# A chain of eight transformer layers on one core: four sums added in SBUF, early weights and inlined preparations in the second attention

## The chip, the cores and the metric

The kernel runs on one core of a Trainium2 chip. The metric is the device time of one execution in microseconds, as the median over the runs. TensorE (PE) multiplies; VectorE (DVE), ScalarE (ACT) and GpSimd (Pool) work on tiles in SBUF; SyncE (SP) issues most transfers. Each engine works through its own instructions in order and meets the others at semaphores.

## The reference

Four blocks, each an attention over a context of 77 rows and a feed-forward, act on x of 2 x 1024 rows of 256 numbers, all in float32. What the change touches is the end of the first block, the second attention, and the start of the second feed-forward (two layers of local attention):

```
x = x + L0_ffn(layernorm(x))               # 64 experts, 8 per row
# second attention, one head of 256:
q = layernorm(x) @ Wq + bq;  k = ctx @ Wk + bk;  v = ctx @ Wv + bv
s = where(key_mask, -inf-like, q @ k.T / 16)
x = x + softmax(s) @ v @ Wo + bo
x = x + L1_ffn(layernorm(x))               # two local layers
```

## The kernel before

The rows of x are 16 tiles of 128. A stage is a block: all engines meet at its start and at its end. Data of a stage sits in SBUF tensors of its scope; x itself (`k.x`, 128 x 16 x 256) stays in SBUF through stages.

*The end of the experts* (`narrow_experts`). Pool scatters the experts' outputs into four sums in DRAM, `sums[0..3]`, in turn; x was stored into `sums[0]` before, so that x after the layer is the total of the four. SP's last load of the stage is that of the last expert pair.

*The second attention* (`second_attention`). The context's keys and values are folded into the weights once: `fold` = Wq times the keys, `vw` = values times Wo, `crow` = bq times the keys plus the mask's addend, as one row. TensorE needs nine small and large loads for it (L2203), VectorE masks the result (L2087 to L2096). Then a loop of 16 tiles with `every_step`, which at step s calls each phase for tile s - lag. Per tile: statistics, aggregate and epsilon on VectorE (`stats`, `aggr`, `eps`), the power -1/2 on Pool, `norm`, two transposes on TensorE (`turn`), a copy (`copy_x`), the score matmuls (`score`: two parts of the row `crow`, four of `fold`), `maximum`, `exp`, `turn_p`, `copy_p`, `mix`, and `add` into x. x of a pair of tiles is loaded from `sums[0]` by SP, and Pool adds `sums[1]` to `sums[3]` onto it by accumulating transfers, one behind the other (L2063).

Between these, the same loop prepares the fourth attention in eight pairs of heads: at odd steps from 3 TensorE projects (`keys_values3`), at even steps from 4 it folds (`fold_queries3`, `fold_values3`); ScalarE copies the results (L2182, L2186) into two alternating buffers, and SP stores them to DRAM (L2046, L2049). A buffer is free again when its store is complete. In SP's order the loads for the third attention (`h.load`) and for the local layers (`local.load_first`, 5.4 MB) stand ahead of the first of these stores. `keep_warm` issues extra matmuls on zeros.

Behind the loop `prepare_heads` makes keys, values and split biases of the third attention, and stores them with seven small transfers. `norm_scales` is a block of its own that turns the statistics of x into mean and 1/deviation for the local layers. In `local_attention` VectorE norms the first tiles, clears some tiles and multiplies four tables; TensorE waits for all of it (`ready`) before its first transpose (L3200).

Of the kernel before, what the change touches and what calls it, by code (L numbers as in the profile page):

```python
# [141 lines left out]
def norm_scales(nc, k):  # L142


    old, runs = begin_stage(k)
    sc = Scope(k, k.ctx, f"n{k.stage}")
    aggregated, rooted = sc.sem("aggregated"), sc.sem("rooted")
    inverted = sc.sem("inverted")
    with nc.Block() as block:
        @block.sync  # L150
        def _(sp):
            for n0, n1 in runs:
                sp.sem_clear(range(n0, n1))

        @block.vector
        def _(dve):
            for t in range(T):
                nc.vector.bn_aggr(k.mv[:, t, :], k.stats[:, t, :]).then_inc(aggregated, 1)
            dve.wait_ge(aggregated, T)
            nc.vector.tensor_scalar(k.var[:, :], k.mv[:, :, 1], LN_EPS, None, ALU.add).then_inc(aggregated, 1)  # L160
            nc.vector.tensor_copy(k.mean[:, :], k.mv[:, :, 0]).then_inc(aggregated, 1)
            dve.wait_ge(rooted, 1)
            nc.vector.reciprocal(k.rstd[:, :], k.std[:, :]).then_inc(inverted, 1)
            dve.wait_ge(inverted, 1)

        @block.scalar
        def _(act):
            act.wait_ge(aggregated, T + 1)
            nc.scalar.activation(k.std[:, :], k.var[:, :], ACT.Sqrt).then_inc(rooted, 1)
    old.close()  # L170
# [1236 lines left out]
class Heads:  # L1407
# [3 lines left out]
    def __init__(self, k, d):  # L1411
# [6 lines left out]
        self.loaded, self.pattern_in, self.values_in, self.bo_in = s.lasting_sems("in", 4)  # L1418
# [10 lines left out]
    def prepare(self, s, wk, wv):  # L1429


        self.wk, self.wv = wk, wv
        self.bk, self.parity, self.bv, self.bo = s.sb("hbk", [P, DC]), s.sb("hparity", [P, 2]), s.sb("hbv", [1, D]), s.pair("hbo", [2, D])
        self.prepared = s.sem("hprepared")

    def load(self, sp, next_bo):
        d = self.d
        sp.dma_start(self.wk[:, :, :], d["wk"].rearrange("(c p) n -> p c n", p=P)).then_inc(self.prepared, 16)
        sp.dma_start(self.wv[:, :, :], d["wv"].rearrange("(c p) n -> p c n", p=P)).then_inc(self.prepared, 16)
        for t, n in ((self.bk, "bk"), (self.parity, "parity"), (self.bv, "bv")):  # L1440
            sp.dma_start(t[:, :], d[n]).then_inc(self.prepared, 16)
        for i, bo in enumerate((d["bo"], next_bo)):
            sp.dma_start(self.bo[0][i:i + 1, :], bo).then_inc(self.prepared, 16)
        sp.dma_start(self.values_dram, d["pattern"]).then_inc(self.pattern_in, 16)
        sp.dma_start(self.bq[:, :], d["bq"]).then_inc(self.loaded, 16)
# [7 lines left out]


def prepare_heads(nc, k, s, block, h, third, banks, one, kt, v, v_free):


    wk, wv, bk, bv, parity, bo = h.wk, h.wv, h.bk, h.bv, h.parity, h.bo
    bks, rest = s.sb("hbks", [P, DC]), s.sb("hrest", [2, D])
    parts = [s.sb(f"hpart{i}", [2, D], BF16) for i in range(3)]  # L1460
    k_ps, v_ps = banks
    scaled, kt_made, kt_copied, v_made, split = (s.sem("h" + n) for n in ("scaled", "ktmade", "ktcopied", "vmade", "split"))
    keys_made, v_copied = s.sem("hkeysmade"), s.sem("hvcopied")

    @block.sync
    def _(sp):
        sp.wait_ge(split, 5)
        for i in range(3):
            sp.dma_start(h.bo3[i:i + 1, :], parts[i][0:1, :]).then_inc(h.bo_in, 16)
            sp.dma_start(third.parts[i:i + 1, :], parts[i][1:2, :]).then_inc(h.bo_in, 16)  # L1470
        sp.wait_ge(v_copied, 1)
        sp.dma_start(h.v_dram, v[:, :, :]).then_inc(h.bo_in, 16)
        sp.wait_ge(h.bo_in, 112)

    @block.tensor
    def _(pe):
        pe.wait_ge(h.prepared, 112)
        for c in range(DC):
            for dc in range(DC):
                last = nc.tensor.matmul(k_ps[:, c * B * J:(c + 1) * B * J], wk[:, dc, c * P:(c + 1) * P], k.ctx_t[:, dc, :], start=dc == 0, stop=dc == DC - 1)  # L1480
        last.then_inc(kt_made, 1)
        for b in range(B):
            for dc in range(DC):
                nc.tensor.matmul(v_ps[0:J, b * D:(b + 1) * D], k.ctx_t[:, dc, b * J:(b + 1) * J], wv[:, dc, :], start=dc == 0, stop=False)
            last = nc.tensor.matmul(v_ps[0:J, b * D:(b + 1) * D], one[:, 0:J], bv[:, :], start=False, stop=True)
        last.then_inc(v_made, 1)

    @block.scalar
    def _(act):
        act.wait_ge(h.prepared, 112)  # L1490
        nc.scalar.mul(bks[:, :], bk[:, :], 1 / 4).then_inc(scaled, 1)
        act.wait_ge(scaled, 1)
        act.wait_ge(kt_made, 1)
        for c in range(DC):
            last = nc.scalar.activation(kt[:, c, :, :].rearrange("p b j -> p (b j)"), k_ps[:, c * B * J:(c + 1) * B * J], ACT.Identity,
                                        bias=bks[:, c:c + 1], scale=1 / 4)
        last.then_inc(kt_copied, 1)
        act.wait_ge(v_made, 1)
        act.wait_ge(*v_free)
        nc.scalar.copy(v[:, :, :].rearrange("p b d -> p (b d)"), v_ps[0:J, :]).then_inc(v_copied, 1)  # L1500

    @block.vector
    def _(dve):
        dve.wait_ge(h.prepared, 112)
        step = 0

        def then(ins):
            nonlocal step
            step += 1
            ins.then_inc(split, 1)  # L1510
            dve.wait_ge(split, step)
        then(nc.vector.tensor_copy(parts[0][:, :], bo[0][:, :]))
        then(nc.vector.tensor_tensor(rest[:, :], bo[0][:, :], parts[0][:, :], ALU.subtract))
        then(nc.vector.tensor_copy(parts[1][:, :], rest[:, :]))
        then(nc.vector.tensor_tensor(bo[1][:, :], rest[:, :], parts[1][:, :], ALU.subtract))
        then(nc.vector.tensor_copy(parts[2][:, :], bo[1][:, :]))
        dve.wait_ge(kt_copied, 1)
        for c in range(DC):
            for i in range(2):
                last = nc.vector.tensor_scalar(h.keys[:, c, :, i, :], kt[:, c, :, :], parity[:, i:i + 1], None, ALU.mult)  # L1520
        last.then_inc(keys_made, 1)
        dve.wait_ge(keys_made, 1)
        dve.wait_ge(v_copied, 1)


def head_attention(nc, k, name, d):
# [9 lines left out]
    with ExitStack() as ctx:  # L1536
# [38 lines left out]
        with nc.Block() as block:  # L1575
# [252 lines left out]
            @block.tensor  # L1828
            def _(pe):
                pe.wait_ge(h.loaded, 64)  # L1830
                pe.wait_ge(h.bo_in, 112)
                pe.wait_ge(ahead.router_in, 16 * ahead.router_n)
                pe.wait_ge(started, 1)

# [1916 lines left out]
```

## Time and profile before

| | us |
|---|---|
| median of 3 runs | 2460.49 (2446.01 to 2460.51) |
| profiled execution | 2466.53 |
| its span, first to last instruction | 2464.7 |
| TensorE busy | 2142.2 (87%) |
| VectorE busy | 1115.8 (45%) |
| ScalarE busy | 951.2 (39%) |
| Pool busy | 672.1 (27%) |

All times in the rows below count from the first instruction of the profiled execution. A row of the timeline gives start, duration, engine, line, operation and tiles, and in brackets how long the engine was idle before and what released it. PEld is the load of weights into TensorE, which overlaps PE.

### The profile page before, as it was taken

The numbers are of one execution on the slowest core, as the hardware profiler recorded it, in microseconds if no ns is written. First come the engines' busy times: TensorE is split into PE (matmuls) and PEld (weight loads), VectorE is DVE, ScalarE is ACT, GpSimd is POOL, SyncE is SP. The second block draws the span as 40 slices with busy tenths as digits, with TensorE's granted clock in tenths as the row PEclk, the third lists the DMA queues.
The fourth block names the chain that finished last, engine by engine and source line by source line (L and its number), as shares of the span: only waits on it lengthen the run. The fifth ranks groups of instructions, "written<-read, shape, count | busy, mean of one in ns | idle before, by whom it ended". The sixth has DMA issues, their size and how long they took to land. (4 is left out here: it accounts for less than half of the span.)

```text
span 2464.7 us, 38229 instructions
## 1 busy us (share of the span) xinstructions
PE 2142.2 (87%) x12428; PEld 1607.7 (65%) x12428; DVE 1115.8 (45%) x4004; ACT 951.2 (39%) x3088; POOL 672.1 (27%) x582
## 2 busy tenths in 40 slices
PE   5998799656699989989998968879999599779998
PEld 3775478534477745566774556767888377579998
DVE  3686244223577743267763335541222255513332
ACT  2653132123466642166662124422222266323332
POOL 3177556531122210022221001231222212312332
PEclk7997799868899989999999979859999799889999
DMA  9201299794470020100000062011111531182221
GB/s 344 112 30 31 91 315 344 190 236 132 158 283 10 10 60 1 35 7 10 10 10 3 1 242 84 27 37 37 31 33 27 187 102 40 49 313 47 36 35 18
DMA packets 153604, 232.11 MB, mean 94 GB/s; under 512 B 36443, under 2 KB 121328, under 8 KB 152498
## 3 DMA queue, kind: packets, MB, share of 16 engines
q1 hardware_dynamic: 112322, 175.25, 20.6%
q0 software_dynamic: 41088, 54.43, 10.2%
q8 instruction: 103, 1.69, 0.3%
q14 instruction: 91, 0.75, 0.1%
HBM read 142.79 MB, written 101.04 MB: 99 GB/s over the span
## 5 line engine op out<-in xcount | busy, mean ns | idle before, releaser
L3012 POOL TENSOR_TENSOR la_invnorm<-la_clamped,all_minushalf 128x16 f32<-128x16 f32 x32 | 92.9, 2902 | 463.0 <-DVE la_clamped L3079 463.0
L2636 ACT ACTIVATE m3e_ht<-m3e_h_bank,m3w_b 128x128 f32<-128x128 f32 x312 | 89.1, 369 | 187.1 <-PE m3e_h_bank L2609 187.1
L3161 ACT ACTIVATE la_probs<-la_probs,la_nb,la_invnorm 128x256 f32<-128x256 f32 x256 | 150.1, 590 | 5.1 <-DVE la_nb L3101 5.1
L2609 PE MATMUL m3e_h_bank<-m3e_xt,m3e_w 128*128 128x128 f32 x1248 | 147.8, 277 | 0.0
L2609 PEld LDWEIGHTS m3e_h_bank<-m3e_xt,m3e_w 128*128 128x128 f32 x1248 | 144.6, 194 | 0.1
L2581 POOL DMA_INDIRECT out<-m3e_y,m3e_dest x39 | 81.5, 2091 | 224.8 <-DVE m3e_y L2681 217.6
L2620 PE MATMUL m3e_y_bank<-m3w_w,m3e_ht 128*128 x624 | 141.0, 379 | 0.0
L888 POOL DMA_INDIRECT m_xbuf<-m0w_rows,m0w_slots x128 | 128.4, 1003 | 37.7 <-issue 34.6
L2800 ACT ACTIVATE m2e_ht<-m2e_h_bank,m2w_b 128x270 f32<-128x270 f32 x128 | 62.3, 487 | 179.7 <-PE m2e_h_bank L2765 179.7
L2620 PEld LDWEIGHTS m3e_y_bank<-m3w_w,m3e_ht 128*128 128x128 f32 x624 | 115.7, 190 | 14.1
L2740 POOL DMA_INDIRECT m_sum<-m2e_y,m2e_dest x48 | 70.2, 1463 | 200.1 <-DVE m2e_y L2848 194.6
L2765 PE MATMUL m2e_h_bank<-m2e_xt,m2w_w 128*128 128x270 f32 x512 | 122.3, 397 | 0.0
L2392 POOL DMA_INDIRECT m_sum<-m0e_y,m0e_dest x64 | 99.2, 1549 | 83.7 <-DVE m0e_y L2501 47.8
L2775 PE MATMUL m2e_y_bank<-m2e_ht,m2w_w 128*128 128x270 f32 x512 | 119.3, 391 | 0.0
L3096 DVE CUSTOM_DVE_ANT_0 la_probs<-la_score_bank,lo_shut 128x256 f32<-128x256 f32 x256 | 98.0, 420 | 33.9 <-PE la_score_bank L3237 33.9
L2765 PEld LDWEIGHTS m2e_h_bank<-m2e_xt,m2w_w 128*128 128x128 f32 x512 | 97.4, 193 | 19.4
L2775 PEld LDWEIGHTS m2e_y_bank<-m2e_ht,m2w_w 128*128 128x128 f32 x512 | 96.0, 190 | 18.3
L3353 DVE SCALAR_TENSOR_TENSOR lf_hidt<-lf_a_bank,lo_b,lf_gelu 128x512 f32<-128x512 f32 (+1 forms) x48 | 36.0, 750 | 155.5 <-ACT lf_gelu L3409 155.5
L2648 DVE COPY m3e_xt<-m3e_turned_bank 128x256 f32<-128x256 f32 x39 | 16.6, 425 | 177.9 <-PE m3e_turned_bank L2594 177.9
L3453 PE MATMUL lf_y_bank<-lo_w,lf_hidt 128*128 128x256 f32 (+1 forms) x384 | 94.6, 389 | 0.0
L2417 PE MATMUL m0e_gu_bank<-m0e_xt,m0w_wgu 128*128 128x128 f32 x768 | 92.9, 278 | 0.0
L2417 PEld LDWEIGHTS m0e_gu_bank<-m0e_xt,m0w_wgu 128*128 128x128 f32 x768 | 90.0, 195 | 0.6 <-issue 0.6
(490 smaller groups left out, 4880.3 us busy)
## 6 DMA issues: line engine op xcount, KB each, us to landing
m0w_wgu<-in_m_gu SPq DMA_DIRECT2D x32, 768.0 KB, 10.3
m_xbuf<-all_zeros SPq DMA_DIRECT2D x38, 528.0 KB, 6.3
m3e_w<-in_m_w SPq DMA_DIRECT2D x17, 1024.0 KB, 7.4
m2w_w<-in_m_w SPq DMA_DIRECT2D x16, 1024.0 KB, 12.8
m0e_wd<-in_m_down SPq DMA_DIRECT2D x32, 384.0 KB, 11.1
m_xbuf<-all_zeros POOLq DMA_DIRECT2D x16, 576.0 KB, 19.1
m0w_xb<-m_xbuf SPq DMA_DIRECT2D x32, 288.0 KB, 8.3
m_sum<-all_zeros POOLq DMA_DIRECT2D x16, 512.0 KB, 39.2
```

The source lines that it names most:

```text
L888: nc.gpsimd.indirect_dma_start(k.slot_buffers[m.name][0][:, :], bass.IndirectOffsetOnAxis(ahead.slots[:, t, i:i + 1], 0), ahead.rows[t % R ...
L2392: nc.gpsimd.indirect_dma_start(sums[j][:, :], bass.IndirectOffsetOnAxis(dest[q % NY][:, i:i + 1], 0), y[q % NY][:, i, :], None, bounds_che ...
L2417: last = nc.tensor.matmul(gu_ps[u][:, i * 512 + j * P:i * 512 + (j + 1) * P], wgu[q % NG][:, i * DC + c, j * P:(j + 1) * P], xt[u][:, c, i ...
L2609: last = nc.tensor.matmul(h_ps[t % 2][half][:, i * R:(i + 1) * R], w1[t % NW][:, c, f0:f0 + P], xt[t % 2][:, c, :], start=c == 0, stop=c = ...
L2620: last = nc.tensor.matmul(y_ps[t % 2][0:R, 0:D], h_t[t % 2][:, c, :], ahead.w2[:, bass.ts(e, 1), c, :].rearrange("p o f -> p (o f)"), star ...
L2636: last = nc.scalar.activation(h_t[t % 2][:, 4 * half + i, :], h_ps[t % 2][half][:, i * R:(i + 1) * R], m.act, bias=ahead.b1[:, bass.ds(e * ...
L2765: last = nc.tensor.matmul(h_ps[n % 3][:, 0:N], ahead.w1[:, h // 2, c, f * P:(f + 1) * P], xt[h % 2][:, c, :], start=c == 0, stop=c == DC - 1)
L2775: last = nc.tensor.matmul(y_ps[c][:, 0:N], ahead.w2[:, h // 2, f, c * P:(c + 1) * P], h_t[h % 2][:, f, :], start=f == 0, stop=f == HC - 1)
L3012: nc.gpsimd.tensor_tensor(inv_norm[t % 2][:, :], clamped[t % 2][:, :], k.minus_half[:, :], ALU.pow).then_inc(powered.sem, 1)
L3096: last = nc.vector.tensor_tensor_reduce(probs[u][:, hh, :], score_ps[j][:, i * 2 * P:(i + 1) * 2 * P], lo.shut[:, int(t % TB == 0), :], 1. ...
L3161: last = nc.scalar.activation(probs[u][:, hh, :], probs[u][:, hh, :], ACT.Exp, bias=nb[u][:, hh:hh + 1], scale=inv_norm[u][:, hh:hh + 1], ...
L3453: last = nc.tensor.matmul(y_ps[t % 2][:, 0:D], hid_t[g % 2][0:n, c, j * P:(j + 1) * P], w2[0:n, c, :], start=c == 0, stop=c == whole)
```

## The change

*Sums.* x of a pair is loaded by SP with four plain transfers: `sums[0]` into `k.x`, the others into parts of `local.shifted`, a tile that the local layers use later, with two buffers. Pool adds the third and fourth, VectorE the second and then Pool's result.

*Weights.* The eight loads of weights and biases of the second attention are issued by SP at the end of the experts' block, into tiles 6 to 15 of `k.x`, which x itself does not need until later.

*Mask.* `crow` becomes 128 equal rows, made with bq broadcast over 128 columns; it is added on VectorE by the instruction that finds the maximum, and no longer by matmuls. A negate stands between the maximum and `exp`.

*Order on VectorE.* `norm` comes first in a step, and statistics of the next tile at its end.

*Inlined.* The preparation of heads is done in steps 2 (TensorE, ScalarE) and 3 (VectorE) of the loop with buffers of its own, and its stores by SP behind the second folded store. The statistics for the local layers are finished tile by tile in the loop (aggregate, epsilon, power on Pool); `norm_scales` is gone. `local.load_first` stands behind the third folded store and the last load of x.

*Local layers.* Two clears move from VectorE to Pool, and TensorE's first transpose waits for two small clears and these two, no longer for the tables.

```diff
 # narrow_experts, SP, behind the last load
+                sp.wait_ge(r.ahead.x_stored, 16 * (T // 2))
+                load_second_weights(k, sp)
 # second_attention, SP
 def load_x(p):
+    if p >= 2:
+        sp.wait_ge(x_summed, p - 1)
     sp.dma_start(k.x[:, 2 * p:2 * p + 2, :], of_tokens(sums[0], p)).then_inc(x_in[p], 16)
+    for i in range(1, 4):
+        sp.dma_start(addends(p, i), of_tokens(sums[i], p)).then_inc(x_in[p], 16)
...
+ for i in range(4):
+     sp.wait_ge(summed[i], 16 * (M0.ntiles // 4))
+ load_x(0); (mask); load_x(1)
+ h.load(...); (wk3, wv3, wq3, wo3); load_x(2)
+ sp.wait_ge(vw_made, 1); sp.wait_ge(folded, 1)
+ load_x(3); load_x(4); h.load_rest(sp); store3(0); load_x(5); store3(1)
+ (six stores of the split biases, one of the values); load_x(6); store3(2); load_x(7)
+ local.load_first(sp)
+ for i in range(3, A3_PAIRS):
+     store3(i)
 # Pool
-  pool.dma_start(k.x[:, 2 * p:2 * p + 2, :], of_tokens(sums[i], p), accum_op=ALU.add)
+  def sum_half(p):
+      pool.wait_ge(x_in[p], 64)
+      nc.gpsimd.tensor_tensor(addends(p, 2), addends(p, 2), addends(p, 3), ALU.add)
+  every_step(T, (-1, lambda t: t % 2 == 0 and sum_half(t // 2)), (3, power_next), (-1, power))
 # VectorE
+  nc.vector.tensor_copy(bq_wide[:, :, :], bq.unsqueeze(2).broadcast_to([P, DC, P])).then_inc(ready, 1)
+  def sum_x(p):
+      nc.vector.tensor_tensor(x, x, addends(p, 1), ALU.add)
+      nc.vector.tensor_tensor(x, x, addends(p, 2), ALU.add)
-  nc.vector.tensor_reduce(mx[t % 2][:, :], score_ps[:, 0:J], AX, ALU.max, negate=True)
+  nc.vector.tensor_tensor_reduce(probs[t % 2][:, :], score_ps[:, 0:J], crow[1][:, t // TB, :], 1.0, SHUT,
+                                 ALU.add, ALU.max, accum_out=mx[t % 2][:, 0:1])
+  nc.vector.tensor_scalar(nmx[t % 2][:, :], mx[t % 2][:, :], -1.0, None, ALU.mult)
-  every_step(T, (0, stats), (2, invert), (0, aggr), (1, maximum), (0, eps), (3, add), (3, add_stats), (0, norm))
+  every_step(T, (0, norm), (1, maximum), (1, negate), (2, invert), (3, add), (3, next_stats), (3, next_aggr),
+             (-1, lambda t: t % 2 == 0 and sum_x(t // 2)), (-1, stats), (3, next_eps), (-1, aggr), (-1, eps), (1, keep_heads))
 # TensorE
-  nc.tensor.matmul(score_ps[:, 0:J], one[:, :], crow[1][:, b, :], start=True, stop=False)
+  if step == HEAD_STEP:
+      project_heads()
 # local_attention
-                nc.vector.memset(k_t[1][:, :, :], 0.0).then_inc(ready, 1)
-                nc.vector.memset(v[2][:, :], 0.0).then_inc(ready, 1)
+                nc.gpsimd.memset(k_t[1][:, :, :], 0.0).then_inc(cleared, 1)
+                nc.gpsimd.memset(v[2][:, :], 0.0).then_inc(cleared, 1)
-                pe.wait_ge(ready, 8 + (2 if l == 0 else 0))
+                pe.wait_ge(ready, 2)
+                pe.wait_ge(cleared, 2)
 # local_layers
-    norm_scales(nc, k)
```

## Rows read from the trace of the kernel before

**Rows 1.** Waits, 455 to 660 us: waiter and releaser; total, times, longest.
```profile
PE a_fa_bank L2208 <- DMA a_keys<-in_a_mask: 19.8, 1, 19.8
...
DVE a_st L2100 <- DMA all_x<-m_sum: 22.4, 2, 18.4
...
ACT a_a3fold L2182 <- DMA a_dram_vw<-a_a3vw: 13.2, 1, 13.2
...
SPq L2356 <- PEq L2356: 31.0, 1, 31.0
```

**Rows 2.** Timeline, start of the second attention.
```profile
487.67 1.39 PE L2208 MATMUL a_fa_bank<-all_ctxt,a_wk 128*128 128x154 f32 x4 [19.80 <-DMA a_keys<-in_a_mask]
...
495.16 0.30 DVE L2096 TENSOR_TENSOR a_crow<-a_crow,a_addend 1x154 f32<-1x154 f32 x1
...
496.84 0.65 PE L2221 MATMUL a_out_bank<-a_bo,a_one 1*77 1x256 f32 x2
...
515.82 0.69 PE L2229 MATMUL a_turned_bank<-all_ident,a_xn 128*128 128x128 f32 x2 [18.33 <-DVE a_xn L2114]
```

**Rows 3.** Timeline, loop: one pair of steps and the last score.
```profile
586.71 0.44 PE L2239 MATMUL a_score_bank<-a_crow,a_one 1*128 1x77 f32 x2 [1.44 <-ACT a_xnt L2156]
...
590.82 0.44 PE L2239 MATMUL a_score_bank<-a_crow,a_one 1*128 1x77 f32 x2
...
593.41 0.44 PE L2229 MATMUL a_turned_bank<-all_ident,a_xn 128*128 128x128 f32 x2 [0.72 <-DVE a_xn L2114]
...
596.74 0.49 PE L2239 MATMUL a_score_bank<-a_crow,a_one 1*128 1x77 f32 x2 [1.44 <-ACT a_xnt L2156]
...
611.77 0.44 PE L2239 MATMUL a_score_bank<-a_crow,a_one 1*128 1x77 f32 x2
```

**Rows 4.** VectorE's groups, 480 to 640 us: busy us, mean ns, idle before.
```profile
L2132 DVE SCALAR_TENSOR_TENSOR all_x<-a_out_bank,a_inv,all_x 128x256 f32<-128x256 f32 x16 | 7.6, 477 | 2.6 <-PE a_out_bank L2256 2.6
L2136 DVE BATCH_NORM_STATS2 all_stats<-all_x 128x6 f32<-128x256 f32 x16 | 6.8, 427 | 0.5
...
L2121 DVE TENSOR_REDUCE a_mx<-a_score_bank 128x1 f32<-128x77 f32 x16 | 3.8, 237 | 61.5 <-PE a_score_bank L2241 61.5
...
L2108 DVE TENSOR_SCALAR a_ve<-a_mv 128x1 f32<-128x1 f32 x16 | 2.3, 145 | 0.0
...
L3043 DVE TENSOR_TENSOR lo_cosk<-lo_cosk,lo_scales 128x512 f32<-128x512 f32 x1 | 0.7, 673 | 0.0
```

**Rows 5.** Pool's groups, whole span: same columns.
```profile
L3012 POOL TENSOR_TENSOR la_invnorm<-la_clamped,all_minushalf 128x16 f32<-128x16 f32 x32 | 92.9, 2902 | 463.0 <-DVE la_clamped L3079 463.0
...
L3017 POOL COPY la_spread<-la_inv 128x512 f32<-128x512 f32 x32 | 19.5, 610 | 19.0 <-DVE la_inv L3107 19.0
...
L2067 POOL TENSOR_TENSOR a_rstd<-a_ve,all_minushalf 128x1 f32<-128x1 f32 x16 | 8.8, 549 | 70.0 <-DVE a_ve L2108 70.0
```

**Rows 6.** DMA queues, 500 to 530 us: packets, MB, share of 16 engines.
```profile
q0 software_dynamic: 2448, 2.36, 51.6%
q1 hardware_dynamic: 2351, 4.09, 39.8%
```

**Rows 7.** Timeline, behind the loop.
```profile
618.40 0.26 DVE L1512 CAST a_hpart<-a_hbo 2x256 bf16<-2x256 f32 x1
...
621.04 1.32 PE L1480 MATMUL a_fa_bank<-all_ctxt,a_wk 128*128 128x154 f32 x8 [1.51 <-ACT a_a3vw L2186]
...
623.23 0.93 DVE L1520 TENSOR_SCALAR a2h_keys<-a_kt,a_hparity 128x154 f32<-128x154 f32 x4 [3.04 <-ACT a_kt L1495]
...
624.00 0.56 SPq L1469 DMA_DIRECT2D a2h_bo<-a_hpart  x1
...
625.44 0.58 ACT L1500 COPY a_a3vw<-a_fv_bank 77x512 f32<-77x512 f32 x1 [2.32 <-PE a_fv_bank L1485]
...
632.78 0.74 DVE L3029 TENSOR_SCALAR lo_y<-all_x,all_mean,all_rstd 128x256 f32<-128x256 f32 x2 [1.09 <-PEq L149]
...
637.32 0.66 PE L3200 MATMUL la_c_bank<-all_ident,lo_y 128*128 128x128 f32 x2 [11.92 <-DVE lo_sink L3043]
```

More of the change, by code:

```diff
@@ L139, in begin_stage, with second_weights, load_second_weights @@
     return old, runs
[L142 to L170, printed above, removed]
+def second_weights(k):
+    wide = [k.x[:, 8 + 2 * i:10 + 2 * i, :] for i in range(4)]
+    narrow = [k.x[:, 7, DC * i:DC * (i + 1)] for i in range(3)]
+    return (*wide, *narrow, k.x[0:1, 6, :])
+def load_second_weights(k, sp):
+    d = k.second_inputs
+    for t, n in zip(second_weights(k), ("wk", "wv", "wq", "wo", "bk", "bv", "bq", "bo")):
+        sp.dma_start(t, d[n].rearrange("(c p) n -> p c n", p=P) if n in ("wk", "wv") else d[n]).then_inc(k.second_in, 16)
 class Attention:
@@ L1452, in place_values @@
             sp.dma_start(self.values_dram[p:p + rows, :, c, e0:e0 + 16], self.v_dram[j:j + rows, :, 16 * head:16 * head + 16]).then_inc(self.values_in, 16)
[L1455 to L1523, printed above, removed]
@@ new lines, in keep_heads, with then @@
+                def keep_heads(t):
+                    if t != HEAD_STEP:
+                        return
+                    step = 0
+                    def then(ins):
+                        nonlocal step
+                        step += 1
+                        ins.then_inc(h_split, 1)
+                        dve.wait_ge(h_split, step)
+                    dve.wait_ge(heads_in, 112)
+                    then(nc.vector.tensor_copy(hparts[0][:, :], hbo[0][:, :]))
+                    then(nc.vector.tensor_tensor(hrest[:, :], hbo[0][:, :], hparts[0][:, :], ALU.subtract))
+                    then(nc.vector.tensor_copy(hparts[1][:, :], hrest[:, :]))
+                    then(nc.vector.tensor_tensor(hbo[1][:, :], hrest[:, :], hparts[1][:, :], ALU.subtract))
+                    then(nc.vector.tensor_copy(hparts[2][:, :], hbo[1][:, :]))
+                    dve.wait_ge(h_keys_copied, 1)
+                    for c in range(DC):
+                        for i in range(2):
+                            last = nc.vector.tensor_scalar(h.keys[:, c, :, i, :], kt[:, c, :].rearrange("p (b j) -> p b j", b=B), parity[:, i:i + 1], None, ALU.mult)
+                    last.then_inc(h_kept, 1)
@@ L2220, in _ @@
                         nc.tensor.matmul(out_ps[0:J, b * D:(b + 1) * D], vt[:, i, b * J:(b + 1) * J], wo[:, i, :], start=i == 0, stop=False)
-                    last = nc.tensor.matmul(out_ps[0:J, b * D:(b + 1) * D], one[:, 0:J], bo[:, :], start=False, stop=True)
+                    last = nc.tensor.matmul(out_ps[0:J, b * D:(b + 1) * D], one[:, 0:J], bo, start=False, stop=True)
                 last.then_inc(vw_made, 1)
@@ L2305, in _ @@
                         turn_p(step - 2)
+                    if step == HEAD_STEP:
+                        project_heads()
                     if projects(step):
@@ L3476, in local_layers @@
     for l in range(2):
-        old, runs = begin_stage(k) if l else (ExitStack(), [])
+        old, runs = begin_stage(k)
         shifted_in = sems.sems(f"shifted{l}", 4)
```

252 lines of the change are left out of this document (149 added, 103 removed).

## The prediction

> **What bounds the kernel now.** I read the page first: TensorE is busy for 87% of the span, but between 479 and 637 us, in the second attention and the hand-over to the local layers, it is not. So I read the waits of that stretch, then its timeline engine by engine, then the groups that price each operation, then the DMA queues.
>
> The waits [rows 1] show four places. TensorE's first matmul of the stage sits 19.8 us, until the last small load (the mask) has landed. VectorE sits 18.4 us for the first statistics, until the x of the first pair of tiles has been loaded and had three more sums accumulated into it by DMA. ScalarE sits 13.2 us at a copy of folded weights, because the store that frees its buffer is queued on SP behind the loads of the local layers. And SP itself waits 31.0 us at the end of the expert stage with nothing to do.
>
> The timeline gives the ends [rows 2]: preparation by TensorE runs from 487.67 to 497.49 (9.8 us), the mask is done at 495.46, and the first transpose, turn(0), starts at 515.82 after 18.3 us of waiting. In the loop [rows 3], score of one odd tile starts at 586.71, the next at 590.82, the next at 596.74: 4.11 us for a step with a projection, 5.92 for a step with a fold, 10.03 a pair. From turn(0) to score(15) at 611.77 it takes 95.95 us. Behind it [rows 7] come the preparation of the heads, seven small stores, the block for the statistics, and VectorE's first operation of the local layers at 632.78; TensorE's first is at 637.32.
>
> **The change part by part.**
>
> *Start.* The eight weight loads are issued where SP now waits 31.0 us [rows 1], about 1 MB, so they lie beside the end of the experts. They need a price if that cover is gone: 2.9 us per MB (below). TensorE then waits only for the broadcast copy of bq, 256 columns on VectorE, which I put at 0.3 us from the 0.43 of a 256-column statistic [rows 4]. It starts at about 480.3, and 9.8 us later, at 490.1, turn(0) is free to go. The other path is x: four loads of 256 KB each. The DMA queues between 500 and 530 us [rows 6] show the accumulating queue taking 51.6% of 30 us for 2.36 MB, 6.6 us per MB, and the plain one 39.8% for 4.09 MB, 2.9 us per MB. So 1 MB costs 2.9 to 6.6 us; with issue I take 6, landing at 485.5. Pool adds two of the four (128x512). The trace has no such add: below, Pool copies 128x512 in 0.61 us; above, its power takes 2.90 us for 16 columns and 0.55 for one, 0.157 us per column, which would be 80 us [rows 5]. An add is nearest to the copy, with one more input: I take 1.2. Then VectorE's second add 0.67, statistics 0.43 and two small ones of 0.15, the mask about 1.0, norm 0.4 [rows 2, 4]: norm(0) is done at about 489.8. Both paths meet at 490.2. Gain 515.82 - 490.2 = 25.6; by the bounds 22 to 27.
>
> On the Pool add, the Trainium skill, GPSIMD Engine Reference, section "3.1 Elementwise — side-by-side cycle accounting", speaks against giving Pool such work: an add of 2048 fp32 columns took it 4497 ns, 1.96 times VectorE's. Scaled to 512 columns that is an estimate of 1.1 us, and by it the sum would be the same. No row of before shows this add.
>
> *The loop.* A step loses the mask's rank-one matmuls (0.44 at 586.71 [rows 3]), and norm moves ahead of maximum, with the statistics of the next tile a step earlier. It gains VectorE work: a negate, statistics' aggregate and epsilon, and two adds every second step. An odd step on TensorE is 4.11 - 0.44 = 3.7. On VectorE, counted from the end of the score at 0.7: maximum 0.24, negate 0.15, invert 0.15, add 0.48, statistics 0.43, aggregate 0.15, two adds of 0.67, statistics 0.43, three small ones of 0.15: 3.8 in all, to 4.5. Pool then does two powers of 0.55, the first of which overlaps VectorE [rows 4, 5]: 5.35; norm 0.41: turn of the even tile at 5.85. TensorE would have been there 1.45 after the even score (593.41 less its wait of 0.72, less 0.44, from 590.82 [rows 3]), at 5.15, so VectorE sets it, 0.7 late. From there to the next score it takes 3.33 today (593.41 to 596.74), and 0.5 more because maximum and add now stand behind norm: 3.85. A pair is 9.7 against 10.03: hardly shorter; VectorE becomes the bound of every second step.
>
> The preparation of the heads moves into steps 2 and 3. On TensorE it costs 621.04 to 625.4, 4.4 us, and ScalarE's copy 0.58 stands ahead of the next x; on VectorE the split chain is 618.40 to 620.19, 1.8, and the keys 0.93 [rows 7]. Ramp: turn(0) to score(0) 1.0; step 1 4.0; step 2 4.4 + 0.6 + 1.25 = 6.25; steps 3 and 4 as a pair behind the chain: 0.7 + 3.8 + 2.7 + 0.45 + 3.85 = 11.5, and 1 for the third pair of x. (Its load stands behind 6.5 MB on SP, 7.5 at 2.9 us per MB: it lands at 479.5 + 22 + 2 = 503.5, and is wanted then.) Five pairs 48.5, one odd step 3.7.
>
> SP's order: loads of x wait for buffers two pairs back and stand behind the stores of steps 4, 6 and 8, always some four steps ahead of their use, so they are hidden. But the loads of the local layers (5.4 MB) now stand ahead of the fourth store, so that the copy of step 14 waits for them instead of the copy of step 8. Issued at about 537 behind 1 MB of x, they are through at 537 + 6.4 * 2.9 = 556 if nothing holds them, and the copy is due at 559.5: the stall is between 0 and the 13.2 of [rows 1]. I take 5, since the same loads took longer than their bytes before. With 2 for whatever else the ramp loses the loop is 1.0 + 4.0 + 6.25 + 12.5 + 48.5 + 3.7 + 5 + 2 = 83. Gain 95.95 - 83 = 13. By the bounds (stall 0 to 13, pair 9.3 to 10.9): -4 to 21.
>
> On the loads of x the Trainium skill, DMA: Bandwidth & Descriptors, section "Issuing engines are not separate DMA queues", says that transfers of any issuing engine run on the same 16 DMA engines, so that a move from Pool's queue to SP's brings no bandwidth. By it alone x would still cost 6.6 us per MB, which is the first rival below.
>
> *Tail.* After score(15) at 611.77 SP is through with its last store at 624.0 [rows 7]; the split, the seven small stores, the heads' matmuls and the block for the statistics are gone, and VectorE starts 1.1 after, as after a block today. 632.78 - 611.77 = 21.0 becomes 13.3: gain 7.7 (6 to 8.5).
>
> *Prologue of the local layers.* TensorE's first operation there waits for two memsets and four table products on VectorE, of which lo_sink is the last [rows 7]. Now it waits for two memsets of 128x512 on Pool, between 0 and the 0.61 of a copy each [rows 5]; I take 0.5. In the first layer 637.32 becomes 632.78 + 0.75 + 0.55 = 634.1: 3.2. In the second, where no two norms (0.8) stand ahead of it, I take 2.4. The table products stay, beside the first projection. Gain 5.6 (2 to 6).
>
> Sum: 25.6 + 13 + 7.7 + 5.6 = 51.9. The profiled execution took 2466.53, so 2414.6; it lies 6.0 above the median of the runs, 2460.49, so 2408.6 for the median. The bounds of the terms add to 26 and 62.5, so 2434 to 2398; the runs of before spread 14.5 downward, which I allow half of at the low end: 2392.
>
> **Rivals.** *Loads set the pace.* If plain loads of x cost what accumulating ones do, x of the first tile is 2.4 late beyond what I took, the third pair comes at 479.5 + 3 * 6.6 + 4.5 * 2.9 = 512.4, 9 late, and the stall at step 14 grows by some 5: gain 35, 2425. Against it: 4.09 MB on the plain queue at 2.9. *The stall comes back and VectorE is dearer than counted.* Stall 13, pair 10.9: 8 and 6 us less, and 2 in the ramp: gain 36, 2424. For it: the chain has nine dependent operations, each with a wait that I gave nothing. *Little remains*, within 1%: both of these together with a start that saves only the 7.4 us of the weights. Against it: 18.4 us of the first x come from a chain of four transfers that no longer exists. *The early weights do not come early*, because the expert loads hold the queue: then TensorE starts at 487.67 as now, gain 44; against it, 31 us of cover. *Slower: Pool's add.* Pool has one add and four powers a pair, X + 2.2; it sets the pair from X = 7.5 us on, each us more costs 8, and the gain is gone at X = 14; over 1% slower from 17. At the 80 us of the power's rate it would be hundreds. Against it: the 0.61 of a copy of the same size.
>
> **Numbers.** Forecast as worked out (gain 43 to 65) 0.70, loads set the pace 0.09, stall and VectorE 0.09, little remains 0.08, Pool's add 0.04. (The weights' rival is inside the first.) A change under 1%, 24.6 us, cannot be told from none here. Faster by over 1% is the first three less a little, 0.87; within 1% 0.09; slower 0.04. The range 2392 to 2434 takes in the first three; the tails and the last two are left out, about 2 in 10.
>
> **What would show it.** Right: the first matmul of the stage at about 480, turn(0) near 490; no wait of VectorE for x beyond a microsecond after the first; pairs of 9.7 with turn waiting for norm in even steps; one wait of ScalarE for a store at step 14 of 0 to 10 us; local layers starting near 586. Wrong: Pool's add over 2 us, a wait of the adds for x at steps 3 or 5, pairs over 10.5, or the stretch from the first local operation on longer than before.

## The result and the profile after

The changed kernel takes 2408.12 us (median of 10 runs, 2399.58 to 2412.59), the kernel before 2458.04 in the same comparison (10 runs, 2446.01 to 2466.57): a ratio of 0.9795, 95% interval 0.9773 to 0.9816, so 45 to 56 us less. The forecast was 2408.6. Its profiled execution took 2411.77 us with a span of 2410.0, 54.8 us less than the profiled one of before; the two lie 3.7 and 8.5 above their medians.

Timeline of the kernel after, start of the stage, beside [rows 2] (first Pool's last scatter of the experts; its row of before stands in the next fence):

```profile
467.77 1.54 POOL L2399 DMA_INDIRECT m_sum<-m0e_y,m0e_dest  x1 [0.30 <-issue]
...
474.99 4.45 PE L2199 MATMUL a_fa_bank<-all_ctxt,all_x 128*128 128x154 f32 x16 [12.37 <-DVE a_bqwide L2009]
...
482.19 1.26 POOL L1989 TENSOR_TENSOR lo_shifted<-lo_shifted 128x512 f32<-128x512 f32 x1 [12.88 <-DMA lo_shifted<-m_sum]
483.20 0.35 DVE L2011 TENSOR_SCALAR a_factor<-a_keys 128x154 f32<-128x154 uint8 x1 [8.36 <-DMA a_keys<-in_a_mask]
...
483.62 0.68 DVE L2017 TENSOR_TENSOR all_x<-all_x,lo_shifted 128x512 f32<-128x512 f32 x1
...
486.09 0.65 PE L2212 MATMUL a_out_bank<-all_x,a_one 1*77 1x256 f32 x2
...
487.32 0.44 PE L2220 MATMUL a_turned_bank<-all_ident,a_xn 128*128 128x128 f32 x2 [0.57 <-DVE a_xn L2038]
```

```profile
472.82 1.55 POOL L2392 DMA_INDIRECT m_sum<-m0e_y,m0e_dest  x1 [0.30 <-issue]
```

From the last scatter to turn(0) it takes 19.55 us, 43.0 before. The 18.4 us in which VectorE waited for x [rows 1] are gone. Preparation on TensorE takes 11.75 us (474.99 to 486.74), not 9.8, but it does not end last: turn(0) waits another 0.57 us for VectorE's norm. VectorE's own path is held by two loads: x has landed at 482.19, when Pool's add starts, and the mask's load, which stands ahead of the sums in VectorE's order, only at 483.20.

The same in the loop, beside [rows 3]: the preparation of the heads in step 2, a pair of steps, the last ones, and the first operations of the local layers, beside [rows 7]:

```profile
492.30 2.26 PE L2251 MATMUL a_fa_bank<-all_ctxt,a_hwk 128*128 128x154 f32 x8
494.35 1.91 PE L2255 MATMUL a_fv_bank<-a_hwv,all_ctxt 128*77 128x256 f32 x4
...
500.24 0.69 PE L2220 MATMUL a_turned_bank<-all_ident,a_xn 128*128 128x128 f32 x2
...
524.69 1.13 PE L2230 MATMUL a_score_bank<-a_fold,a_xnt 128*128 128x77 f32 x4 [1.43 <-ACT a_xnt L2135]
...
529.47 0.56 PE L2230 MATMUL a_score_bank<-a_fold,a_xnt 128*128 128x77 f32 x4
...
530.48 0.41 DVE L2038 TENSOR_SCALAR a_xn<-all_x,a_mv,a_rstd 128x256 f32<-128x256 f32 x1 [0.83 <-POOL a_rstd L1993]
...
533.89 1.26 POOL L1989 TENSOR_TENSOR lo_shifted<-lo_shifted 128x512 f32<-128x512 f32 x1
533.97 1.34 DVE L2038 TENSOR_SCALAR a_xn<-all_x,a_mv,a_rstd 128x256 f32<-128x256 f32 x1 [0.83 <-POOL a_rstd L1993]
...
567.76 0.86 ACT L2171 COPY a_a3fold<-a_fa_bank 128x154 f32<-128x154 f32 x4 [4.23 <-DMA a_dram_vw<-a_a3vw]
...
575.94 0.57 PE L2230 MATMUL a_score_bank<-a_fold,a_xnt 128*128 128x77 f32 x4
...
589.33 0.74 DVE L3038 TENSOR_SCALAR lo_y<-all_x,all_mv,all_rstd 128x256 f32<-128x256 f32 x2 [6.43 <-remote]
...
590.22 0.66 PE L3208 MATMUL la_c_bank<-all_ident,lo_y 128*128 128x128 f32 x2 [6.69 <-DVE lo_shifted L3047]
```

The heads hold TensorE for 8 us, eight matmuls taking 2.26 us where [rows 7] have 1.32. The scores start at 524.69, 529.47 and 535.01: 4.78 and 5.54 us, a pair of 10.3. ScalarE's wait for a store stands at step 14, 4.2 us against 13.2. A norm takes 0.41 us, and 1.34 where Pool's add begins just ahead of it (6 of the 16).

The granted clock (columns: us, then busy time with count of PE, PEld, DVE, ACT and POOL, then PEclk, DMA share, GB/s), while the heads run in the kernel after:

```profile
490.00:500.00 10.00, 9.29 (x27) 5.66 (x27) 4.24 (x18) 2.18 (x9) 1.10 (x2) 0.52 1.04 397
```

TensorE is busy for 9.29 of 10 us at 0.52, about its lower level of 1.2 GHz; just before, from 487 to 491 us, it had waited 0.55 to 1.1 us ahead of each transpose and score.

Term by term, in the times of the two profiles:

| term | forecast | measured | from |
|---|---|---|---|
| start | 25.6 | 23.5 | scatter to turn(0), 43.0 to 19.55 |
| loop | 13 | 7.3 | turn(0) to score(15), 95.95 to 88.6 |
| tail | 7.7 | 7.6 | score(15) to VectorE's local start, 21.0 to 13.4 |
| prologues | 5.6 | 6.7 | VectorE's start to first transpose 4.54 to 0.89 and 4.97 to 2.23, together 6.4; behind the first tiles 3.6 and 3.2 |
| sum | 51.9 | 45.1 | |

The prologues are read where the difference of the two profiles has settled. In the first layer 1.0 us of the 3.65 is lost again in the first projections, which run longer in the kernel after, but by the second tile VectorE's operations lie 47.0 us apart, 3.6 more than its start of the layers did (632.78 and 589.33), before and after:

```profile
662.42 1.28 DVE L3076 TENSOR_REDUCE la_ss<-la_squares 128x8 f32<-128x512 f32 x2 [2.46 <-ACT la_squares L3170]
```

```profile
615.41 1.28 DVE L3083 TENSOR_REDUCE la_ss<-la_squares 128x8 f32<-128x512 f32 x2
```

The second layer's rows, before and after:

```profile
1034.19 0.42 DVE L3358 TENSOR_TENSOR lo_y<-lo_y,lf_y_bank 128x256 f32<-128x256 f32 x1 [2.56 <-PE lf_y_bank L3453]
...
1039.16 0.66 PE L3200 MATMUL la_c_bank<-all_ident,lo_y 128*128 128x128 f32 x2 [5.00 <-DVE lo_sink L3043]
...
1060.39 0.69 DVE L3064 TENSOR_TENSOR la_cosed<-la_q_bank,lo_cosq 128x512 f32<-128x512 f32 x1 [1.04 <-PE la_q_bank L3213]
```

```profile
986.24 0.42 DVE L3366 TENSOR_TENSOR lo_y<-lo_y,lf_y_bank 128x256 f32<-128x256 f32 x1 [2.56 <-PE lf_y_bank L3461]
...
988.47 0.41 PE L3208 MATMUL la_c_bank<-all_ident,lo_y 128*128 128x128 f32 x2 [2.27 <-DVE lo_cosq L3050]
...
1009.26 0.69 DVE L3071 TENSOR_TENSOR la_cosed<-la_q_bank,lo_cosq 128x512 f32<-128x512 f32 x1 [0.41 <-PE la_q_bank L3221]
```

VectorE's rows are 47.95 us apart at the end of the first layer, and 51.13 behind the first tile of the second: 3.2.

54.8 less 45.1 leaves 9.6 us (by the unrounded numbers) in stretches whose code is the same or nearly so: 5.0 ahead of the stage (the last scatter at 472.82 and 467.77), 4.9 in the third attention, where TensorE was busy 5.3 us less for the same work, at a granted clock of 0.78 against 0.76; what is left nearly cancels (columns as above, first before, then after):

```profile
1436.70:1687.90 251.20, 193.90 (x1247) 163.01 (x1248) 109.79 (x569) 95.84 (x330) 43.86 (x49) 0.76 0.29 99
```

```profile
1387.00:1633.30 246.30, 188.61 (x1248) 158.11 (x1249) 109.71 (x569) 95.46 (x330) 43.83 (x49) 0.78 0.29 101
```

In the experiments below the last scatter starts between 465.9 and 471.7 us, with the code ahead of it unchanged in all but three (late_weights, and the matmuls in warm_start and best), so some us come and go there; the third attention, too, moves by some us between profiles. Whole times are therefore good to about 5 us between experiments; stretches of the trace are finer, and I read those.

### The profile page after: what moved, and what is told of

It reads as the page before. It is cut to its first block and busy times, and to the rows that moved or that the text cites. A ratio compares the mean times of both kernels' runs of the same rounds, so it can differ in the third digit from the quotient of the medians.

```text
span 2410.0 us, 38243 instructions
## 1 busy us (share of the span) xinstructions
PE 2134.0 (89%) x12396; PEld 1601.3 (66%) x12396; DVE 1137.9 (47%) x4062; ACT 947.9 (39%) x3085; POOL 662.3 (27%) x586
```

## The experiments

All start from the kernel after. "Stretch" is from Pool's last scatter to the first local transpose: 164.5 us before, 122.45 after.

| run | median us | ratio to before [95%] | stretch |
|---|---|---|---|
| warm_loop | 2406.57 | 0.9790 [0.9752, 0.9829] | 120.2 |
| vector_add | 2409.40 | 0.9790 [0.9752, 0.9829] | 121.2 |
| warm_sums | 2404.51 | 0.9781 [0.9740, 0.9822] | 114.2 |
| x_first | 2407.55 | 0.9792 [0.9756, 0.9828] | 116.5 |
| dma_sums | 2466.48 | 1.0042 [1.0020, 1.0063] | 182.6 |
| dma_sums_ahead | 2427.37 | 0.9867 [0.9837, 0.9896] | 134.8 |
| late_weights | 2408.39 | 0.9789 [0.9758, 0.9820] | 122.6 |
| heads_back | 2412.85 | 0.9802 [0.9762, 0.9842] | 120.0 |
| warm_start | 2410.17 | 0.9801 [0.9773, 0.9829] | 118.7 |
| x_half_spread | 2395.36 | 0.9741 [0.9701, 0.9780] | 104.7 |
| best | 2400.93 | 0.9763 [0.9739, 0.9787] | 107.5 |
| ramp | 2396.53 | 0.9750 [0.9723, 0.9778] | 104.0 |

**What sets a pair of steps: warm_loop, vector_add, warm_sums, x_first.**

```diff
+                        pe.wait_ge(fold3_copied, (step - 4) // 2 + 1)
+                        for _ in range(4):   # behind fold_values3
+                            nc.tensor.matmul(fa_ps[1][:, 0:4 * P], none[:, :], ...)
```

> Edit of the kernel after: behind fold_values3 of every even step TensorE does four more dummy matmuls (bf16, 128x512, about 0.3 us each) while it would wait 1.43 us for ScalarE's copy of x. Question: pairs in the loop took 10.3 us, not 9.7. Theory A (VectorE's chain from the odd score to the norm of the next even tile sets the pair; TensorE's lower clock counts only in that the score itself takes 1.14 instead of 0.56): pair 10.3 -> 9.85, the turn of the even steps waits about 1 us for norm instead of 0.26; some 2.7 us less in all. Theory B (TensorE at its lower clock sets the pair, an odd step of 4.78 instead of 3.7): pair 9.2, turn waits no longer than now; some 6.5 us less. If the matmuls do not keep the clock up, nothing changes.

Timeline of warm_loop, TensorE:

```profile
533.59 0.67 PE L2230 MATMUL a_score_bank<-a_fold,a_xnt 128*128 128x77 f32 x4 [0.47 <-ACT a_xnt L2135]
...
536.78 0.56 PE L2230 MATMUL a_score_bank<-a_fold,a_xnt 128*128 128x77 f32 x4
...
539.39 0.44 PE L2220 MATMUL a_turned_bank<-all_ident,a_xn 128*128 128x128 f32 x2 [1.21 <-DVE a_xn L2038]
...
543.45 0.67 PE L2230 MATMUL a_score_bank<-a_fold,a_xnt 128*128 128x77 f32 x4 [0.47 <-ACT a_xnt L2135]
```

The odd step fell from 4.78 to 3.19, and the even one grew to 6.67: a pair of 9.86, as theory A has it (9.85), with the turn waiting 1.21 us for norm. TensorE's clock is real in the odd step, but VectorE takes it back.

```diff
-                every_step(T, (-1, lambda t: t % 2 == 0 and sum_half(t // 2)), (3, power_next), (-1, power))
+                every_step(T, (3, power_next), (-1, power))          # Pool
+                    nc.vector.tensor_tensor(addends(p, 2), addends(p, 2), addends(p, 3), ALU.add)   # in sum_x
```

> Edit of the kernel after: VectorE does all three adds of a pair of tiles, Pool none. Theory A (VectorE's chain sets the pair): the chain is 0.69 us longer, pair 10.3 -> 11.0, turn waits about 0.95 for norm; against that the norm of odd tiles takes 0.41 again instead of 1.34, worth about 0.9 once at step 1; 3 us more in all. Theory B (TensorE's clock sets it): pair stays within 0.3 of 10.3. My forecast's side question: the start is not changed by more than 0.5, since the preparation on TensorE ends after the sums.

Timeline of vector_add, TensorE: a pair at the lower and one at the full clock.

```profile
513.57 1.13 PE L2230 MATMUL a_score_bank<-a_fold,a_xnt 128*128 128x77 f32 x4 [1.44 <-ACT a_xnt L2135]
...
518.34 0.56 PE L2230 MATMUL a_score_bank<-a_fold,a_xnt 128*128 128x77 f32 x4
...
524.61 0.67 PE L2230 MATMUL a_score_bank<-a_fold,a_xnt 128*128 128x77 f32 x4 [1.44 <-ACT a_xnt L2135]
...
527.80 0.56 PE L2230 MATMUL a_score_bank<-a_fold,a_xnt 128*128 128x77 f32 x4
...
535.19 0.67 PE L2230 MATMUL a_score_bank<-a_fold,a_xnt 128*128 128x77 f32 x4 [1.44 <-ACT a_xnt L2135]
```

11.04 us for the pair with the slow scores (10.32 in the kernel after) and 10.58 for the other (9.86 in warm_loop): the added 0.69 shows as 0.72 in both. That VectorE's chain sets the pair is shown at both clocks; theory B falls. The stretch did not grow by the 3 us that I expected, as steps 1 and 2 were shorter here (10.4 against 13.3); the granted clock from 490 to 500 us was 0.68, against 0.52 in the kernel after. turn(0) came 19.9 us after the last scatter, against 19.55: the start did not move.

```diff
-                (3, next_aggr), (-1, lambda t: t % 2 == 0 and sum_x(t // 2)), (-1, stats), ...
+                every_step(T, (0, norm), (-1, lambda t: t % 2 == 0 and sum_x(t // 2)), (1, maximum), ...
```

> Edit of the kernel after: the four dummy matmuls of warm_loop, and VectorE's two adds of the next pair stand ahead of maximum in the odd step, where it waits 0.88 for the score, instead of behind add. Theory A: chain shorter by 1.35 less 0.45 of later maximum, so pair 9.85 -> about 8.95, 8 us less than the kernel after in all. Theory B: as warm_loop, about 9.2, since VectorE is not what sets it.

Pairs are 9.23 (3.57 + 5.67), 0.63 below warm_loop, where I expected 0.9: maximum starts 1.54 us behind the start of the score instead of 0.70, 0.84 later where I took 0.45. The stretch is 8.2 shorter, as A forecast, but only in part for its reason: steps 5 to 12 give 4.4 of that, the rest comes in the first four steps, the last three and the start.

```diff
                    if folds(step):
                        copy_fold3((step - 4) // 2)
+                        copy_x(step)          # not at the head of the next step
+                        copy_vw3((step - 4) // 2)
```

> Edit of the kernel after: in an even step ScalarE copies the turned x ahead of the folded values, not behind them. Theory A: the odd score starts 1.4 earlier, but maximum then waits for the norm of the odd tile, which Pool's add beside it stretches from 0.41 to 1.34 us, so that only about 0.55 of it arrives: pair 9.7, 4 us less in all. Theory B (TensorE's wait of 1.43 and the lower clock behind it set the pair): both go, pair near 8, 14 us less.

Pairs alternate between 8.83 and 10.1 to 10.8; four of them, from 512.26 to 550.80, take 9.6 each, where A says 9.7 and B near 8. The stretch is 6.0 shorter, nearer to A's 4 than to B's 14. Maximum waits for the stretched norm: in the pair that starts at 521.09 the score is done at 521.76 and maximum starts at 522.82.

**What the four loads side by side are worth: dma_sums, dma_sums_ahead.**

```diff
-                        sp.dma_start(addends(p, i), of_tokens(sums[i], p)).then_inc(x_in[p], 16)
+                    pool.dma_start(k.x[:, 2 * p:2 * p + 2, :], of_tokens(sums[i], p), accum_op=ALU.add)
```

> The kernel after with one part undone: the three further sums are accumulated into x by DMA from Pool's queue, as in the kernel before; no add on VectorE or Pool. Theory (my forecast's largest term is this chain of four transfers): turn(0) comes 18 to 24 us later than in the kernel after, at about 31 to 37 us after the stage's start; the loop is up to 3 us shorter, since VectorE loses the two adds of each second step; 15 to 22 us more in all. Rival (the early weights and the order of the loads brought it, the chain is hidden behind TensorE's preparation): under 5 us more.

The start is as expected: turn(0) comes 40.9 us after the last scatter, 21.3 later. The loop, 127.5 us, is not, and it made the kernel 0.4% slower than before. I had kept the order of the loads on SP, where later pairs of x stand behind stores, and Pool's powers behind accumulations that wait for those loads. So I built the order of the kernel before around it:

```diff
+                for p in range(4, NP):    # all of x ahead of the first store
+                    load_x(p)
+                    if p >= 3:            # Pool: accumulations three pairs ahead of the powers
+                        power_at(2 * (p - 3))
```

> As dma_sums, but every load of x is issued before the first store, and Pool issues its accumulations three pairs ahead of the powers, both as in the kernel before. Question: the 39 us that the loop of dma_sums lost. Theory (they came from the order on SP and Pool's queue that I built, not from the accumulation itself): turn(0) 22 us later than in the kernel after as in dma_sums, the loop within 3 of its 88; 18 to 25 us more in all. Rival (accumulating transfers set the loop's pace as well): loop 100 or above, 35 us more or above.

Waits of dma_sums_ahead, 475 to 515 us (total, times, longest):

```profile
DVE a_st L2032 <- DMA all_x<-m_sum: 26.9, 1, 26.9
```

turn(0) is 21.0 later than in the kernel after, the loop 80.4 us, 8.2 shorter than its 88.6, where I expected it within 3: 2.2 of that in step 2, and pairs of 8.4 to 9.7 from step 7 to step 12, where VectorE has no adds. So the stretch is 12.4 us longer. The median is 19.3 higher, inside the 18 to 25, but partly by luck: of the 17.2 us between the two profiles some 4 lie behind the stretch, where the code is the same. The rival falls, and the 39 us of dma_sums came from the queue order. So the four loads side by side give 21 at the start, and the loop, where VectorE now has the adds, takes 8 of that back.

**What the early weights and the moved heads are worth.**

```diff
-                load_second_weights(k, sp)    # end of the experts
+                load_second_weights(k, sp)    # start of the second attention, ahead of load_x(0)
```

> The kernel after with one part undone: the eight weight loads are issued at the stage's start, ahead of x, not at the end of the experts. Theory: TensorE's first matmul comes 6 to 8 us later (8.2 after the stage's start in the kernel before, with more small loads in front), and turn(0) as much, since the preparation ended last; 6 to 8 us more. Rival (x ended last): x itself is later by only 3, turn(0) by 3 or less.

turn(0) comes 23.9 us after the last scatter, 4.3 later, between the two, and follows the preparation without a wait, so here that did end last. But the stretch is 122.6, the same as in the kernel after: step 2 takes 5.8 us instead of 10.4, step 3 3.2 instead of 4.3. The granted clock while the heads run in late_weights:

```profile
490.00:500.00 10.00, 8.33 (x43) 4.82 (x42) 6.40 (x22) 5.17 (x14) 2.87 (x4) 1.00 1.02 410
```

So the 4.4 us that I took for the heads hold at the full clock (1.22 + 1.02 + 0.65 + 1.09 + 0.65 = 4.6 here), and 8 us is the same work at the lower one. Ahead of the heads TensorE waited 0.23 to 0.66 us at a time here, 0.55 to 1.1 in the kernel after. Step 4 then takes 12.9 instead of 8.5, as VectorE waits 1.77 us for the third pair of x, which lies behind the weights. score(4) starts 48.8 us after the last scatter, 46.6 in the kernel after; the last 2 go in later pairs at the higher clock, on which I would not count. Of 4.3 at turn(0), 0 to 2 are left.

```diff
-                           (-1, eps), (1, keep_heads))
+                           (-1, eps))
+                keep_heads(HEAD_STEP)     # likewise project_heads, copy_heads and the seven stores, behind the loop
```

> The kernel after with one part undone: the preparation of the heads stands behind the loop again, its seven small stores too, with the rest of the kernel after as it is. Theory: step 2 loses some 5.5 of its 10.4 us and step 4 the 2.7 of the keys and the split, the tail gains 8 to 9 (the heads' matmuls 4.4, their copies and keys 1.6, the small stores 3): between 1 us less and 2 us more in all, so that moving them was worth nearly nothing. Rival (my forecast's price, 4.4 on TensorE inside the loop against the whole of the tail): 4 us more or above.

Step 2 falls by 6.6 to 3.9 and the tail grows by 4.0 (17.4), half of what I expected. Step 4 gains nothing (10.65 against 8.47), since the third pair of x is not there. Timeline of heads_back:

```profile
502.71 0.69 DVE L2017 TENSOR_TENSOR all_x<-all_x,lo_shifted 128x512 f32<-128x512 f32 x1 [2.57 <-DMA lo_shifted<-m_sum]
502.76 1.77 POOL L1989 TENSOR_TENSOR lo_shifted<-lo_shifted 128x512 f32<-128x512 f32 x1 [4.81 <-DMA lo_shifted<-m_sum]
...
507.48 0.44 PE L2220 MATMUL a_turned_bank<-all_ident,a_xn 128*128 128x128 f32 x2 [3.75 <-DVE a_xn L2038]
```

This is the floor of the ramp: in the kernel after, Pool can add the third pair of x at 500.39, 32.6 us after the last scatter (here 31.4), behind 6.5 MB of other loads. Whatever makes the first steps faster runs into it. score(4) comes 41.7 us after the last scatter, 4.9 earlier than in the kernel after, the tail takes 4.0 of that back, and the stretch is 2.4 us shorter. The median alone, 4.7 us higher, would speak for the rival; but the spans of the two profiles, 3.3 us apart, differ by 3.6 ahead of the last scatter and by some 2 behind the stretch, both in code that is the same. By the stretch, moving the heads was worth nothing that I can tell, and the rival (my price of them inside the loop) is not borne out; the whole time cannot decide it.

```diff
+                for _ in range(36):       # TensorE, behind the last matmul of the experts
+                    nc.tensor.matmul(turned_ps[0][:, 0:4 * P], nought[:, :], ...)
```

> Edit of the kernel after: TensorE does 36 dummy matmuls (bf16, 128x512) behind its last matmul of the experts, where it otherwise waits 12.4 us for the second attention. Theory (the heads took 8 us in step 2, not 4.4, and the preparation 11.75, not 9.8, because TensorE came to them from that wait at its lower clock): preparation some 8 us, step 2 some 4 to 6 instead of 10.4; from the last scatter to the first local matmul 4 to 6 us less than the 120 to 122 of the kernel after and the late-weights kernel. Rival (the clock falls again before, in the gap that is left between the stages, or the loads in flight at that time slow TensorE): step 2 stays at 8 to 10.

Preparation takes 9.25 us (475.77 to 485.02) instead of 11.75, but turn(0) comes 19.1 us after the last scatter, against 19.55, since it now waits 2.58 us for norm: the two paths were close, and VectorE's holds it. The granted clock was at its full level up to that wait and at the lower one behind it:

```profile
481.00:485.00 4.00, 4.00 (x20) 2.18 (x18) 1.37 (x4) 0.00 (x0) 1.26 (x1) 1.00 0.85 275
487.00:497.00 10.00, 7.97 (x26) 5.80 (x27) 6.75 (x23) 3.91 (x11) 2.89 (x4) 0.50 1.03 409
```

Step 2 took 8.5. The theory holds for the preparation, not for the heads. What decides the clock of step 2 stays open.

**Towards a faster version.**

```diff
+                    if p >= 1:            # sum_half on Pool: not beside the norm
+                        pool.wait_ge(normed, 2 * p)
-                local.load_first(sp)      # ahead of the fourth store
+                local.load_attention(sp, 0)     # ahead of load_x(4), with shut
+                local.load_tables(sp, 0)
+                local.load_forward(sp, 0)       # ahead of the fourth store
```

> Three edits of the kernel after: ScalarE copies x ahead of the folded values (x_first); Pool's add waits until the norm of the odd tile is done; and the first loads of the local layers (attention, tables) are issued ahead of the fifth pair of x, only the feed-forward ones ahead of the fourth store. If Pool's add stretches norm (1.34 against 0.41): with the add behind it norm takes 0.41 everywhere, and the pair goes from the 8.8 of x_first to 7.9. Rival (norm is slow in these steps for another reason, or the add then stretches another operation of VectorE): pair stays at 8.8. The wait of ScalarE for a store (4.2, and 4 to 5 in the faster versions) should be gone; if a store was not what held it, it stays. In all 4 + 4 + 5 us less than x_first at best, 5 at least.

Timeline of x_half_spread: the add now begins behind the norm.

```profile
526.46 0.41 DVE L2043 TENSOR_SCALAR a_xn<-all_x,a_mv,a_rstd 128x256 f32<-128x256 f32 x1 [0.83 <-POOL a_rstd L1998]
...
527.02 1.27 POOL L1994 TENSOR_TENSOR lo_shifted<-lo_shifted 128x512 f32<-128x512 f32 x1 [0.59 <-DVE a_xn L2043]
```

All 16 norms take 0.41 us: Pool's add made them slow. But the four pairs from 508.75 to 544.96 take 9.05 each, 0.6 less than in x_first, not the 0.9 that I expected; the fastest, at a granted clock of 1.00 throughout, is 8.43, and the last two, with the clock at 0.68 from 532.0 to 535.4 us and 0.86 from there to 540.0, take 9.4 and 9.5. No wait of ScalarE for a store is left (x_first still had 5.6). The stretch is 11.9 shorter than in x_first, 17.8 than in the kernel after, and the median 12.8 below it; the intervals of the two ratios overlap (0.9701 to 0.9780 and 0.9773 to 0.9816).

```diff
-                           (-1, eps), (1, keep_heads))
+                           (-1, eps))                # x_half_spread and warm_start, and
+                keep_heads(HEAD_STEP)              # the split and keys behind the last tile
```

> The three edits of x_half_spread, the dummy matmuls of warm_start, and VectorE's part of the heads (split and keys, 2.8 us) behind its last tile instead of in step 4, with the six small stores ahead of the last fold's store. Theory (VectorE's chain sets the loop, TensorE's clock the ramp): from the last scatter to the first local matmul 104.6 -> 98, step 2 at 4 to 6, step 4 at 6 to 7; about 6 us less than x_half_spread's 2395.4. Rival (the small stores stretch the tail by what step 4 gains, and the clock is not held): no less than 2394.

The rival holds: the tail grew to 16.95 us, with SP waiting for the split and issuing the small stores ahead of the last fold's store (issued at 568.8, 564.7 in x_half_spread), and step 4 stayed at 9.5, as the third pair of x arrives at 500.3 again.

```diff
+                load_x(2)                            # ahead of wq3 and wo3
-                           (-1, eps), (1, keep_heads))
+                           (-1, eps), (0, keep_heads))
```

> The three edits of x_half_spread, and two in the ramp: the third pair of x is loaded ahead of the two query and output weights (2 MB) instead of behind them, and VectorE's part of the heads (split and keys, 2.8 us) stands at the end of step 2, where VectorE waits 3.1 us for the score while TensorE does the heads, not in step 4. Theory (step 4, 9.4 us, is the third pair of x landing 26 us after the stage's start, Pool's add beside VectorE's and the 2.8 of the heads): step 4 from 9.4 to 5.5, from the last scatter to the first local matmul 104.6 -> 100.5, about 2391 us. Rival (the weights pushed back then hold the first fold, at step 4 as well): step 4 stays above 8, the time at 2395.

Step 4 fell from 9.4 to 6.55, most of the way to the 5.5 that I expected, but the stretch only from 104.65 to 104.0, and the time not at all: a step between scores at 8.85 has appeared further on. Timeline of ramp:

```profile
522.10 0.69 DVE L2022 TENSOR_TENSOR all_x<-all_x,lo_shifted 128x512 f32<-128x512 f32 x1 [0.88 <-DMA lo_shifted<-m_sum]
522.15 1.77 POOL L1994 TENSOR_TENSOR lo_shifted<-lo_shifted 128x512 f32<-128x512 f32 x1 [2.90 <-DMA lo_shifted<-m_sum]
...
526.87 0.44 PE L2230 MATMUL a_turned_bank<-all_ident,a_xn 128*128 128x128 f32 x2 [3.46 <-DVE a_xn L2043]
```

The fifth pair of x stands behind the tables that x_half_spread had moved ahead of it. That the loads could be spread so that neither pair waits was not tried.

## Why the forecast held, and where its terms missed

The waits that the forecast named are those that went, but three of its sizes were wrong, and that the time came out to half a microsecond is luck: two terms were too large, and a remainder made up for them. The terms measure 45.1, not 51.9, in a pair of profiles that are 54.8 apart and medians that are 49.9 apart. The 4.8 us between 45.1 and 49.9 are not placed: of the kernel before there is one profile, and stretches with the same code move by some us between profiles.

*Start.* The order of the steps held: the first matmul came 7.2 us after the last scatter (480.3 less 472.82 is 7.5), both paths met within a microsecond, and Pool's add took 1.26 (I took 1.2). By the estimate that the forecast scaled from the Trainium skill (GPSIMD Engine Reference, section "3.1 Elementwise — side-by-side cycle accounting"), 1.1, the sum is the same. Both paths were taken too short. "9.8 us later" measured 11.75, at a granted clock of 0.50 from 475 to 480 us and 0.64 to 485. On the other path, "with issue I take 6" measured 7.7 (482.19 less the stage's start at 474.45), and VectorE's second add came 0.9 behind the end of Pool's, as the mask's load had held the first: norm(0) was done 19.5 us after the last scatter, not 17.0. This path ended last, so it alone is enough for the 2.1 that the term lacks; warm_start, with the preparation 2.5 shorter, moved turn(0) by 0.5. That the chain of transfers carries the term is shown (21 in dma_sums_ahead). That the early weights come early is shown too, by the 4.3 of late_weights; but my account stopped at turn(0), and by the end of the stretch they had brought nothing (122.6 and 122.45).

*The loop* missed by nearly half, 7.3 for 13, in three sizes. "Step 2 4.4 + 0.6 + 1.25 = 6.25" measured 10.4: the heads' price was read at the full clock behind the loop, and paid at the lower one inside it. "A pair is 9.7 against 10.03" measured 10.3: that VectorE sets it, by way of norm in even steps, is shown by vector_add and warm_loop, but the chain began at a score of 1.13 us, not 0.7; at the full clock it is 9.86. "One odd step 3.7" measured 6.06 behind the store's wait. Against these, step 1 took 2.84 for 4.0, and the 2 of slack was not needed. The wait at step 14, 4.2 for 5, is where it was forecast, and for the stated reason: x_half_spread takes part of those loads from in front of it and it is gone.

*Tail and prologues* held to 0.1 and 1.1; the prologues brought more than forecast. They were read from the two traces, not undone one by one.

*The rivals.* Loads do not set the pace in the kernel after. While the first of them run, from 474 to 484 us, the queue shows (packets, MB, share of 16 engines)

```profile
q1 hardware_dynamic: 2459, 2.26, 76.0%
```

which is 3.4 us per MB, near the 2.9 of [rows 6] and far from 6.6. But the first pair landed 1.7 us later than I took, and the third, which I put at 503.5, 30.7 us after the last scatter (measured 32.6), is the floor under step 4 in late_weights, heads_back and best. Of the rival of the stall and a dearer VectorE, the pairs came half way (10.3, between 9.7 and 10.9), but for another reason: 0.46 of it is the score at the lower clock (10.32 against 9.86 in warm_loop). The stall was 4.2, not 13.

## What to carry to other kernels

A duration carried from one stage to another must be carried with its clock: the same eight matmuls took 1.22 us at a granted clock of 1.00 and 2.26 at 0.52. A gain at the head of a stage counts only up to the next thing that was just hidden, here the third load; follow the chain to the end of the stage before adding terms. And when a part is undone to price it, its old order of queues has to come back with it: the same transfers made the stretch 60 us longer in the wrong order and 12 in the right one.

## What was not expected of the hardware

VectorE's norm, a tensor_scalar on 128x256, took 1.34 us instead of 0.41 whenever Pool's 128x512 add had begun some 0.07 us ahead of it, and the add kept its 1.26. With the add behind the norm (x_half_spread), or with no add on Pool (vector_add), all 16 took 0.41. The Trainium skill, SBUF — State Buffer, section "Who interferes with whom", says that the two engines share a pair of ports, that whoever issues first holds it for its whole instruction, and that tensor_scalar can enter the modes that use it; the trace agrees in that norm ended 0.16 us behind the add. Only these 0.16 of its own 0.41 came behind it, though: held for the add's remaining 1.19 and then run in full it would have taken 1.60. VectorE's own add of 128x512 took 1.76 us instead of 0.66 beside Pool's (x_half_spread, at 498.34 and 498.29). In the other order Pool pays: where VectorE's add began 0.05 us ahead (heads_back, 502.71 and 502.76), it kept its 0.69 and Pool's took 1.77. The forecast had priced the move of an add to Pool by Pool's time alone.
